# Reordered stages in a pipelined attention and MLP kernel: x later, a free quad between gate and up

## The edit

The stages get another order and other units (`x`, `q` behind `k2`, `k3`, `v0`; no stage at 27, between gate0 and up0; `out0` last), and VectorE's order follows it. `units_of_x` goes ahead of the taking of q, and `x_normal` behind the taking of o. GpSimd forms the second inverse root ahead of its second key range, and its third range waits until VectorE has taken the turned x_q. The queue writes q ahead of the third key range. TensorE's branch for exact maxima goes from unit 35, ahead of v2, to unit 33, behind the values. In the tail, TensorE multiplies one quad of values ahead of the product of the last batch but one, and the last h is transposed by TensorE and copied by VectorE.

```diff
-STAGE_AT = {"k0": 1, "down": 3, "out1": 5, "k1": 7, "o": 9, "wo": 11, "x": 13, "k2": 15, "q": 17, "k3": 19, "v0": 21,
-            "xq": 23, "gate0": 25, "up0": 27, "v1": 29, "bound": 31, "flag": 33, "v2": 35, "out0": 39,
-            "gate1": 41, "up1": 43, "v3": 45}
-
-TURN_AT = [38, 49]
-
-MAXIMUM_AT = STAGE_AT["v2"]
+STAGE_AT = {"k0": 1, "down": 3, "k1": 5, "out1": 7, "o": 9, "wo": 11, "k2": 13, "k3": 15, "v0": 17, "x": 19,
+            "q": 21, "xq": 23, "gate0": 25, "up0": 29, "bound": 31, "flag": 33, "v1": 35, "gate1": 37,
+            "v2": 41, "up1": 43, "v3": 45, "out0": 49}
+
+TURN_AT = [38, 50]
+
 STAGE_ORDER = sorted(STAGE_AT, key=STAGE_AT.get)
 MLP_ORDER = ["late", "out1", "o", "wo", "xq", "down"]
...
         k_first = score_banks[:len(CHUNKS)]
         v_first = [score_banks[4], score_banks[5], score_banks[0], score_banks[1]]
-        gate_last, up_last = ([score_banks[2 * i + t] for t in range(TH)] for i in range(2))
+        gate_last, up_last, hq_last = ([score_banks[2 * i + t] for t in range(TH)] for i in range(3))
...
         gate_made = sem("gate_made")
         up_made = sem("up_made")
         h_turned = sem("h_turned")
+        hq_turned = sem("hq_turned")
+        hq_t_ready = sem("hq_t_ready")
         down_made = sem("down_made")
         gen_scored = sem("gen_scored")
...
                         sp.dma_start(q_rows[row:row + RUN_ROWS, par, :, :], src).then_inc(q_spread, DMA)
             def spread(n, par):
-                for i in range(len(SPLITS)):
+                for i in range(len(SPLITS) - 1):
                     write_k(n, i)
                     spread_k(n, par, i)
                 write_q(n)
                 spread_q(n, par)
+                write_k(n, len(SPLITS) - 1)
+                spread_k(n, par, len(SPLITS) - 1)
             def store(f):
                 sp.wait_ge(out_ready, f + 1)
...
                 if prep:
                     inverse_root(b + 1, var_ready, var_eps, rstd, rstd_ready)
                     split_k(b + 1, 0)
+                if mlp:
+                    inverse_root(b - 1, var2_ready, var_eps2, rstd2, rstd2_ready)
+                if prep:
                     split_k(b + 1, 1)
                 if mlp:
-                    inverse_root(b - 1, var2_ready, var_eps2, rstd2, rstd2_ready)
+
+                    pool.wait_ge(xq_t_ready, b)
                 if prep:
                     split_k(b + 1, 2)
                     spread_shift(b + 1, 1 - par)
...
             batches(act, iteration)
             for t in range(TH):
                 tanh_gate(B - 1, t, gate_last[t])
-            for t in range(TH):
-                turn_h(B - 1, t)
         @block.tensor
...
                 bank = stage if use is not None else up_last[t]
                 pe.matmul(bank[:, :], xq_t[:, t * P:(t + 1) * P], w_tern[:, 1, :], start=True, stop=True).then_inc(up_made, 1)
+            def turn_last(f, t):
+
+                pe.wait_ge(hq_ready, TH * f + (t + 1))
+                for c in range(INNER // P):
+                    last = pe.transpose(hq_last[t].bitcast(BF16)[:, c * P:(c + 1) * P], h_q[:, t, c * P:(c + 1) * P], id16[:, :])
+                last.then_inc(hq_turned, 1)
+
             def make_down(f, use):
-                pe.wait_ge(h_turned, DMA * (TH * f + TH))
+                if isinstance(f, int) and f == B - 1:
+                    pe.wait_ge(hq_t_ready, TH)
+                else:
+                    pe.wait_ge(h_turned, DMA * (TH * f + TH))
                 take_stage(use)
                 for t in range(TH):
                     for c in range(INNER // P):
...
                     for i in range(len(CHUNKS)):
                         if prep and u == STAGE_AT[f"k{i}"]:
                             make_k(n, i, stage_use(b, f"k{i}"))
-                    if prep and u == MAXIMUM_AT:
-                        exact_maximum(n, 1 - par, stage_use(b, "v2"))
                     for i in range(len(V_STEPS)):
                         if prep and u == STAGE_AT[f"v{i}"]:
                             make_v(n, i, stage_use(b, f"v{i}"))
...
                             values(b, par, k)
                         elif not is_first(b):
                             values(b - 1, 1 - par, QUADS + k)
+                    if prep and u == STAGE_AT["flag"]:
+                        exact_maximum(n, 1 - par, stage_use(b, "flag") + 1)
                 if is_first(b):
                     pe.wait_ge(w_ready, 1)
...
             pe.wait_ge(v_ready, len(V_STEPS))
             batches(pe, iteration)
+            values(B - 1, (B - 1) % 2, QUADS - 2)
             make_down(B - 2, stage_use(B, "late"))
-            for k in range(QUADS - LAG, QUADS):
-                values(B - 1, (B - 1) % 2, k)
+            values(B - 1, (B - 1) % 2, QUADS - 1)
             f = B - 1
             turn_out(f, 1, stage_use(B, "out1"))
             turn_o(f, stage_use(B, "o"))
...
             for t in range(TH):
                 make_gate(f, t, None)
                 make_up(f, t, None)
+            for t in range(TH):
+                turn_last(f, t)
             make_down(f, stage_use(B, "down"))
...
                 dve.drain().then_inc(xq_ready, 1)
             def units_of_x():
+                dve.drain()
                 dve.tensor_scalar(gate_half[:, :], x_unit[:, :], half_gate[:, 0:1], None, ALU.mult)
                 dve.tensor_scalar(up_unit[:, :], x_unit[:, :], w_mean[:, 1:2], None, ALU.mult)
                 dve.drain()
...
                 dve.drain()
                 dve.tensor_scalar(h_q[:, cols, :], hid[:, cols, :], MAGIC, QMAX, ALU.subtract, ALU.min)
                 dve.drain().then_inc(hq_ready, len(halves))
+
+            def take_last(t):
+                dve.wait_ge(hq_turned, t + 1)
+                dve.tensor_copy(hq_t[:, t, :], hq_last[t].bitcast(BF16)[:, 0:INNER])
+                dve.drain().then_inc(hq_t_ready, 1)
             def take_down(f):
                 dve.wait_ge(down_made, f + 1)
...
                 if mlp:
                     copy_acc(f, 1)
                 if prep:
+                    take_k(n, 1)
+                else:
+                    skip(1)
+                if mlp:
+                    take_out(f, 1)
+                    take_o(f)
+                else:
+                    skip(2)
+                if prep:
                     x_normal(n)
                 if mlp:
-                    take_out(f, 1)
+                    take_wo(f, other)
                 else:
                     skip(1)
                 if prep:
-                    take_k(n, 1)
+                    take_k(n, 2)
                 else:
                     skip(1)
                 if mlp:
-                    take_o(f)
-                    take_wo(f, other)
-                else:
-                    skip(2)
+                    normalise_x(f)
+                if prep:
+                    take_k(n, 3)
+                else:
+                    skip(1)
+                if mlp:
+                    largest_x()
+                    scale_x()
+                if prep:
+                    x_bias(other)
+                    take_v(n, other, 0)
+                else:
+                    skip(1)
+                if mlp:
+                    round_x()
                 if prep:
                     take_x(n)
-                    x_bias(other)
                 else:
                     skip(1)
                 if mlp:
-                    normalise_x(f)
-                if prep:
-                    take_k(n, 2)
+                    units_of_x()
+                if prep:
+                    take_q(n)
                 else:
                     skip(1)
                 if mlp:
-                    largest_x()
-                if prep:
-                    take_q(n)
-                    take_k(n, 3)
-                else:
-                    skip(2)
-                if mlp:
-                    scale_x()
-                    round_x()
-                if prep:
-                    take_v(n, other, 0)
-                else:
-                    skip(1)
-                if mlp:
-                    units_of_x()
                     take_xq(f)
                 else:
                     skip(1)
...
                     take_gate(f, 0)
                     take_up(f, 0)
                 else:
+                    sum_weights()
                     skip(2)
-                if is_first(b):
-                    sum_weights()
-                if mlp:
-                    largest_h(0)
-                if prep:
-                    take_v(n, other, 1)
-                else:
-                    skip(1)
                 copy_acc(b, 0)
                 if prep:
                     take_bound(n)
                     take_flag(n)
                     exact_maximum(n, other)
+                else:
+                    skip(2)
+                if mlp:
+                    largest_h(0)
+                if prep:
+                    take_v(n, other, 1)
                     split_shift(n)
```

(49 more changed lines are left out.)

## The program it belongs to

```python
def act_quant(x):
    scale = 127.0 / clip(max(abs(x), axis=-1), 1e-05)
    return clip(round(x * scale), -128, 127) / scale

def weight_quant(w):
    scale = 1.0 / clip(mean(abs(w)), 1e-05)
    return clip(round(w * scale), -1, 1) / scale

def bitlinear(x, w): return act_quant(x) @ weight_quant(w).T

# x: 16 x 256 x 128, ctx: 16 x 1601 x 96
q, k, v = layernorm(x) @ wq + bq, ctx @ wk + bk, ctx @ wv + bv      # 16 heads of 8
x = x + softmax(q @ k.T / sqrt(8)) @ v @ wo + bo
n = layernorm(x)
x = x + bitlinear(silu(bitlinear(n, w_gate)) * bitlinear(n, w_up), w_down)   # inner width 512
```

## Where the time went without the edit

| | before |
|---|---|
| time, median of 3 runs | 991.93 us (991.71 to 996.36) |
| profiled execution: time, span | 991.8 us, 989.6 us |
| TensorE products, busy | 873.7 us (88%) |
| ScalarE, busy | 812.2 us (82%) |
| VectorE, busy | 527.8 us (53%) |
| GpSimd, busy | 183.3 us (19%) |
| granted TensorE clock, mean | 0.954 |
| chain that ended last | TensorE 49%, ScalarE 25%, VectorE 12%, issue 4% |

### Its profile

One profiled execution on the slowest core, in us unless ns is written; L12 is line 12 of the kernel. 1 busy time (PEld: TensorE's weight loads), 2 busy tenths in 40 slices (PEclk: granted clock), 3 DMA queues, 4 the chain that ended last, 5 costly groups with the idle time before them and its releaser, 6 DMA issues.

```text
span 989.6 us, 20561 instructions
## 1 busy us (share of the span) xinstructions
PE 873.7 (88%) x7787; PEld 316.5 (32%) x7818; DVE 527.8 (53%) x1666; ACT 812.2 (82%) x884; POOL 183.3 (19%) x220
## 2 busy tenths in 40 slices
PE   6399989899998999999899989989999998999981
PEld 5033333333333333333323333333333333233220
DVE  6143654646465565655647465564746556464334
ACT  3289889897987979798798989879897987989980
POOL 0130402122031211302121130212113021220000
PEclk8599999999999999999999999999999999999995
DMA  4987564727546382754728375472837447292000
GB/s 108 159 139 127 86 97 89 119 58 127 91 86 102 78 123 65 116 94 83 113 65 121 75 121 93 80 112 67 128 72 120 77 97 111 65 132 40 7 17 16
DMA packets 100626, 90.89 MB, mean 92 GB/s; under 512 B 26675, under 2 KB 96916, under 8 KB 100500
## 3 DMA queue, kind: packets, MB, share of 16 engines
q1 hardware_dynamic: 81574, 84.73, 50.4%
q10 hardware_dynamic: 17408, 4.20, 2.6%
q0 software_dynamic: 1536, 0.54, 0.3%
HBM read 60.04 MB, written 25.18 MB: 86 GB/s over the span
## 4 chain that ended last, share of the span: by engine, by line
PE 49%; ACT 25%; DVE 12%; issue 4%; ACTq 3%; DMA 3%; DVEq 2%; another core or an unknown queue 1%; SPq 1%
ACT probs L496 24%; PE acc L645 22%; PE scores L629 12%; PE stage L542 5%; PE stage L551 4%; ACTq L507 3%; DVE xn L1014 2%; DVE x_unit L992 2%; DMA y_t<-ctx_t 1%; ACT gate_tanh L501 1%; PE stage L567 1%; DVE acc_sb L960 1%; PE stage L658 1%; PE stage L673 1%
## 5 line engine op out<-in xcount | busy, mean ns | idle before, releaser
L496 ACT ACTIVATE probs<-scores 128x1024 f32<-128x1024 f32 (+1 forms) x832 | 788.1, 1039 | 136.6 <-PE scores L629 133.0
L645 PE MATMUL acc<-probs,v_ones 128*18 128x512 f32 (+1 forms) x3328 | 450.2, 610 | 9.5 <-issue 5.7
L629 PE MATMUL scores<-q_rows,k_rows 50*128 50x256 bf16 (+1 forms) x3328 | 268.6, 277 | 17.0 <-DMA q_rows<-s_scratch 13.2
L629 PEld LDWEIGHTS scores<-q_rows,k_rows 50*128 50x128 bf16 (+1 forms) x3328 | 129.0, 97 | 401.1 <-ACT probs L496 318.7
L813 DVE TENSOR_SCALAR_CACHE_REDUCE k<-stage 128x512 f32<-128x512 f32 (+1 forms) x60 | 34.4, 574 | 132.3 <-PE stage L542 132.3
L645 PEld LDWEIGHTS acc<-probs,v_ones 128*18 128x18 f32 (+1 forms) x3328 | 58.5, 96 | 96.6 <-ACT probs L496 43.6
L429 POOL TENSOR_TENSOR rstd<-var_eps,minus_half 128x2 f32<-128x2 f32 x32 | 22.5, 702 | 334.6 <-DVE var_eps L868 334.6
L453 POOL TENSOR_TENSOR k_rest<-k,k_parts 128x512 f32<-128x512 f32 (+1 forms) x45 | 50.7, 1126 | 134.2 <-DVEq L817 134.2
L551 PE MATMUL stage<-kv_sb,y_t 97*128 97x128 f32 (+1 forms) x390 | 58.2, 287 | 9.8 <-issue 8.5
L542 PE MATMUL stage<-y_t,kv_sb 97*128 97x512 f32 (+1 forms) x120 | 58.4, 569 | 1.7 <-DMA y_t<-ctx_t 1.7
L439 POOL DMA_DIRECT2D s_scratch<-shift_parts x16 | 8.9, 558 | 256.9 <-DVE shift_parts L954 256.9
(11 more groups left out here) (120 smaller groups left out, 598.6 us busy)
## 6 DMA issues: line engine op xcount, KB each, us to landing
k_rows<-k_scratch SPq DMA_DIRECT2D x192, 128.0 KB, 4.8
k_rows<-k_scratch SPq DMA_DIRECT2D x96, 144.2 KB, 5.7
k_scratch<-k_parts SPq DMA_DIRECT2D x32, 384.0 KB, 5.9
y_t<-ctx_t SPq DMA_DIRECT2D x15, 600.4 KB, 4.7
k_scratch<-k_parts SPq DMA_DIRECT2D x16, 432.8 KB, 4.7
q_rows<-q_scratch SPq DMA_DIRECT2D x96, 64.0 KB, 2.4
q_scratch<-q_parts SPq DMA_DIRECT2D x16, 192.0 KB, 6.8
x_in<-x SPq DMA_DIRECT2D x16, 128.0 KB, 4.7
```

Source lines behind the costliest of these rows:

```text
L496: act.activation(probs[0:n, probs_slot(par, u), :], scores[0:n, SLOTS[par][u], :], ACT.Exp, scale=SCORE_SCALE).then_inc(exped, 1)
L629: last = pe.matmul(scores[0:KEYS[t], SLOTS[par][u], a * BANK + i * SQ:a * BANK + (i + 1) * SQ], k_rows[rows, par, p, t * P:t * P + KEYS[t] ...
L645: last = pe.matmul(acc[32 * c:32 * c + VW, :], v_ones[0:n, par, t, g * STRIPS + c, :], pair, start=(t == 0), stop=(t == TILES - 1))
```

## Timing with the edit

| | before | after |
|---|---|---|
| time, median | 991.82 us (4 runs) | 953.65 us (4 runs, 951.79 to 956.12) |
| profiled execution: time, span | 991.8, 989.6 us | 956.12, 954.3 us |
| TensorE products, busy | 873.7 us (88%) | 872.8 us (91%) |
| ScalarE, busy | 812.2 us (82%) | 812.0 us (85%) |
| VectorE, busy | 527.8 us | 530.5 us |

A forecast was written before the change was run, and what follows sets the result against it. TensorE was taken to bound the time. 14 x (1.9 + 0.3 + 0.5) = 38 us plus 3 us in the tail gave 951 us; short waits made it 955, range 940 to 976.

The forecast's parts named there:

- TensorE bounds, and its idle is what can be won: In a 57 us stretch TensorE is busy 52.56 us, ScalarE 49.88; TensorE's idle, 4.4 us a batch, can be won.
- The turn of x_q: TensorE's wait for the rounded x, 26.1 us in 14 batches, was to go: 1.9 us a batch.
- The up stage: Up's wait for gate, 10.6 us in 20 waits, loses its cause for the first half: 0.3 us a batch.
- v2 into the thin part: v2 goes from the dense part into the part that ScalarE bounds, which may give another 0.5 us a batch.
- The branch, unchanged: TensorE's gap at the branch, 8.5 us in 15 times, is moved and was expected to stay.
- The tail, 3 us less: Two DMA transposes, 2.44 and 2.42 us, become eight TensorE transposes and two copies, estimated at 1.5 us: 3 us less.
- Short waits at q and gate0: x, q, xq and gate0 follow in successive quads; some gain returns as short waits there, moving 951 to 955 us.

## Review

### Why the prediction was right, and where its steps missed

**The main cause.** The kernel fell from 991.8 to 953.7 us (ratio 0.9586), and 955 us was predicted, because TensorE bounds it and stood idle in stages that needed VectorE's result one quad too early. Two changes of the order removed most of that. First, x_q (the rounded x) is rounded ahead of q's split and with two stages (x and q) between it and its turn (its transpose by TensorE), where it was rounded behind q's split and with one (v0) between: it is ready 3.3 us ahead of the turn, and the 26.1 us that TensorE waited there went to nothing. With this front half of the order, the new tail and no wait of GpSimd the kernel took 967.8 us (ratio 0.9735, 0.9694 to 0.9776). Second, the products of gate and up no longer stand in successive quads: a wait of up for gate_act of 20.2 us in 30 times, which the front half alone leaves, goes away. With the whole order and without the new wait of GpSimd the kernel took 949.6 us (0.9541, 0.9503 to 0.9579). The waits cost more than their own length: behind the one at the turn of x_q, in ten batches, TensorE ran for 3.4 us at half clock (granted clock 0.50), about 1.1 us a time. With the waits these stretches went, but for two; that is about 8 of the 35.3 us by which the profiled execution got shorter.

**TensorE bounds, and its idle is what can be won: right, with a part left out.** It was predicted from 52.6 us of products in 57 us. About 25 us of waits went. Busy time seems to have stayed (873.7 and 872.8 us), but the first figure lacks 30 gate products that the trace doesn't record; with them the products took about 10 us less after the change. The prediction put the clock at nothing. The 57 us it was read from lie in the longest part of the program (478 to 649 us) without a stretch at half clock. It also said that TensorE waits a little for ScalarE near the end of a batch. In the 11 us shown for it, 0.52 us is up's wait for gate_act and 0.25 us a gate product without a record; in the whole program the scores waited 1.0 us for ScalarE.

**The turn of x_q, 1.9 us a batch: right in size, half right in cause.** The prediction named q's split and GpSimd's key range as what slowed the chain, and credited both moves. GpSimd's wait put alone into the old order left the time where it was (ratio 1.0009, 0.9982 to 1.0037): the turn's wait went, up's wait rose from 10.6 to 38.6 us, and the half-clock stretches, eight of them, now stood behind up's wait. Without that wait of GpSimd the new order lost nothing. The order did it, by the room ahead of the turn; the move of GpSimd's range did not. The prediction calls this room three stages, the turn's own counted; counted so, it was two before.

**The up stage, 0.3 us a batch: this step missed.** The prediction said that its wait for gate loses its cause in the first half of the tokens. Before, the first half waited only 1.7 us in the 14 middle batches and the second half 7.7; after, the first half waits 9.4 us and the second not at all. The step overlooked what GpSimd's range would meet in its new place: the chain from the taken x_q through `reach_of_q` to gate_act, where q_span went from 0.35 to 1.39 us. With the range started behind that chain the wait is gone and the kernel takes 940.8 us (0.9459, 0.942 to 0.9497). The 1.7 us were not the price of the old placement either. In the ten batches with a stretch at half clock up waited at most 0.12 us in the first half, as TensorE came to it 1.1 us later; in the other four it waited 0.37 us. With the front half of the order alone, and no stretch at half clock, the same placement cost 0.63 us or more in every batch.

The page "SBUF — State Buffer" of the Trainium skill (section "Who interferes with whom") says that VectorE and GpSimd share one pair of ports as an exclusive lock, taken for a whole instruction, and that an operation with one input in SBUF outside the two-port modes stays clear of it. The traces agree: k_span ended at 515.43 us, where GpSimd's subtraction ended at 515.41, and q_span at 517.80, 0.15 us behind the end of the next one. gate_act, which reads PSUM and one tile of SBUF, ran beside GpSimd in 14 batches of the kernel with the range behind `reach_of_q`, and took 0.68 to 0.69 us there as elsewhere.

**v2 into the thin part, 0.5 us a batch: not isolated.** The whole back half gave 1.26 us a batch between the two runs above, and the waits of up that it removed are 1.4 us a batch. v2 now stands between the second half's gate and up, where up waited 0.55 us a batch before and waits no more. So the size is near, but that is a wait for VectorE that went, and not time won by leaving a dense part; v2's move was not run by itself. Neither were the queue's order of q and the earlier second inverse root.

**The branch, unchanged: right.** Its gap was 8.5 us in 15 times before and 7.5 in 12 after; with the branch put back at unit 35 the ratio is 0.9553 (0.9514 to 0.9592), no slower than the kernel after.

**The tail, 3 us less: over-sized.** From the last batch's first tanh to the end, 16.7 us became 14.2, so the transposes by TensorE gave 2.5. (Transposes and copies, estimated at 1.5 us, took 1.7.) But from the first transpose of h in the last batch to that tanh, 26.2 us became 27.4: the second transpose is issued 11.74 us behind the first, where it was 10.19, and the down product and the last values wait for it. With the second transpose at unit 49 as before, in the kernel with the front half of the order alone, these were 26.3 and 10.20 us. The prediction put that at nothing and it cost 1.1. The tail gave 1.4 us in all.

**Short waits at q and gate0, 4 us in all taken off: they came elsewhere, and larger.** In the middle batches neither product waits for VectorE. The scores wait for ScalarE's probabilities instead, 10.9 us against 1.0 before. A wait that the prediction did not name went: `turn_out` for the copied accumulator, 6.6 to 0.8 us, by standing two units later.

The nearness of 955 to 953.7 is in part luck. Up's first half lost 8 us instead of giving 4, and the waits for ScalarE took 10 where 4 were allowed. Up's second half, the accumulator and above all the clock, about 8 us, gave what was not named.

### What to carry to other kernels

In a fixed interleave of small dependent stages, count for each stage the quads between its input's last producer and itself, and give the longest chain on the other engine the most room; the change, which is mostly that, was worth 4% here with no work removed. Before a helper engine's work is moved off one chain, look up which chain runs in the new place: here it only moved the stall, until it was put behind both. Take a small wait behind a larger stall as a lower bound of what that placement costs: here the slow clock behind the stall hid most of it. And look at the granted clock behind each repeated stall, as the stall may cost more than its length.

### What the runs showed of the hardware

A VectorE operation of two columns, 0.17 us alone, took 1.17 us beside a GpSimd subtraction, and the two ended within 0.03 us of each other (587.52 and 587.49 us), so it looks like a wait for the whole instruction, and not like a slowing in proportion to size. It strikes some operations from SBUF to SBUF: k_span 0.23 to 0.87 us, reach 0.49 to 0.73, q_span 0.35 to 1.39. The largest value of x, a reduction of a tile in SBUF, kept its 0.42 us beside GpSimd (14 times, new order without GpSimd's wait). Those that read the stage's bank in PSUM, 128x512 each, kept 0.69 us beside GpSimd and alone: the first copy of k (29 and 16 times in the kernel after) and gate_act.

Waits of TensorE of 1.8 to 2.2 us were often followed by 3.4 us at a granted clock of 0.50: 10 of 14 in the kernel before and 8 of 14 with GpSimd's wait alone in the old order. In the five other runs of the new order or its front half, where no wait between 100 and 900 us is longer than 1.4 us, there is none. The first run of the kernel after has two behind shorter waits (0.66 and 0.79 us), and its repetition has none. At 0.50 eight products of values took 1.91 us, and 1.05 at full clock.
